# Two of four layer normalisations applied on ScalarE as scale and shift

## The diff under test

For the groups of `x1` and `x2`, VectorE makes a column `shift` = -mean * rstd in place of the application. ScalarE makes x * rstd + shift for each tile, and then, after a wait for `norm_ready`, the high halves as before.

```diff
+        shift = sb("shift", 4)
...
+        shift_ready = Signal(sem("shift_ready"), NORMS[:7])
...
# ScalarE
+            def apply(norm, srcs):
+
+                act.wait_ge(shift_ready.sem, shift_ready.at(norm))
+                i = stat_slot(norm)
+                for k, (t, src) in enumerate(zip(norm[1], srcs)):
+                    ins = nc.scalar.activation(tiles_of(xres, t), src, ACT.Identity, bias=shift[:, i + k:i + k + 1], scale=rstd[:, i + k:i + k + 1])
+                ins.then_inc(norm_ready.sem, norm_ready.one(norm))
+
             def x1_hi(norm):
+                apply(norm, [tiles_of(stage, t) for t in norm[1]])
                 act.wait_ge(dh_ready.sem, dh_ready.at(NORMS.index(norm)))
                 act.wait_ge(norm_ready.sem, norm_ready.at(norm))
...
             def x2(g):
                 norm = ("x2", (2 * g, 2 * g + 1))
+                apply(norm, [tiles_of(ytmp, t % 4) for t in norm[1]])
                 act.wait_ge(norm_ready.sem, norm_ready.at(norm))
...
# VectorE
-            def apply(norm, srcs):
+            def offset(norm):
 
                 dve.wait_ge(rstd_ready.sem, rstd_ready.at(norm))
                 i = stat_slot(norm)
-                for k, (t, src) in enumerate(zip(norm[1], srcs)):
-                    ins = nc.vector.tensor_scalar(tile_(xres, t), src, mv[:, 2 * (i + k):2 * (i + k) + 1], rstd[:, i + k:i + k + 1], ALU.subtract, ALU.mult)
-                ins.then_inc(norm_ready.sem, norm_ready.one(norm))
+                n = len(norm[1])
+                m = mv[:, 2 * i:2 * (i + n)].rearrange("p (t k) -> p t k", k=2)[:, :, 0]
+                nc.vector.scalar_tensor_tensor(out=shift[:, i:i + n], in0=m, scalar=-1.0, in1=rstd[:, i:i + n], op0=ALU.mult, op1=ALU.mult)\
+                    .then_inc(shift_ready.sem, shift_ready.one(norm))
...
-            apply(NORMS[0], [tile_(stage, t) for t in NORMS[0][1]])
+            offset(NORMS[0])
...
-                apply(NORMS[k], [tile_(stage, t) for t in NORMS[k][1]])
+                offset(NORMS[k])
                 make_h(k - 1)
                 x1_split(NORMS[k])
...
             def x2_apply(g):
                 norm = ("x2", (2 * g, 2 * g + 1))
                 x2_invert(g)
-                apply(norm, [tile_(ytmp, t % 4) for t in norm[1]])
+                offset(norm)
```

## The computation

```python
def _layernorm(x, axis=-1, eps=1e-05):
    m = jnp.mean(x, axis=axis, keepdims=True)
    v = jnp.var(x, axis=axis, keepdims=True)
    return (x - m) / jnp.sqrt(v + eps)
...
# L0: relu([x, (adj @ x) / deg] @ W.T)
# L1: Ah = adj + eye; dh = rsqrt(Ah.sum(-1)); relu((dh * Ah * dh.T) @ x @ kernel + bias)
# L2: two hypergraph convolutions on (adj != 0), with a relu and a layer norm between
# L3: three products with adj and weights, relu after the first two
x = _layernorm(x + _L0_gnn_ref(x, adj, L0_gnn_W), axis=-1)
x = _layernorm(x + _L1_gnn_ref(x, adj, L1_gnn_kernel, L1_gnn_bias), axis=-1)
x = _layernorm(x + _L2_gnn_ref(...), axis=-1)
x = _layernorm(x + _L3_gnn_ref(...), axis=-1)
```

## The kernel as it stood

| what | value |
|---|---|
| median of 3 runs | 263.42 us (263.03 to 263.65) |
| profiled execution, its time | 263.49 us |
| its span, slowest core (5) | 261.7 us |
| spans of the 8 cores | 258.4 to 261.7 us |
| TensorE matmul busy | 247.4 us, 95% |
| VectorE busy | 153.7 us, 59% |
| ScalarE busy | 82.1 us, 31% |
| granted TensorE clock, core 5 | 1.000 |

### Profiler output for the unedited kernel

How to read it: one execution, slowest core, us unless ns; L and a number is a source line. 1 busy time by engine, 2 the same in 40 slices (tenths; PEclk the granted TensorE clock), 3 DMA queues, 4 the chain that set the end, 5 groups by cost and what they waited for, 6 DMA issues and landing times.

```text
span 261.7 us, 4197 instructions; the slowest of 8 cores (258.4 to 261.7 us)
## 1 busy us (share of the span) xinstructions
PE 247.4 (95%) x1656; PEld 228.2 (87%) x1656; DVE 153.7 (59%) x407; ACT 82.1 (31%) x173; POOL 28.3 (11%) x38
## 2 busy tenths in 40 slices
PE   2599999998989999999999999999999999999993
PEld 2499999877979988888899999988888988899993
DVE  2467469998789785248883197987234411152344
ACT  4469204228121250115553032112038311240000
POOL 0000000000000000011245020244800000000120
PEclk9999999999999999999999999999999999999999
DMA  5999999500020000000000000000000000000112
GB/s 117 282 291 348 329 321 341 174 4 0 0 80 3 1 3 0 0 3 0 0 0 3 4 0 3 0 0 3 0 0 0 3 0 0 1 3 0 44 41 80
DMA packets 9556, 16.21 MB, mean 62 GB/s; under 512 B 960, under 2 KB 4672, under 8 KB 9536
## 3 DMA queue, kind: packets, MB, share of 16 engines
q1 hardware_dynamic: 9536, 15.94, 19.7%
HBM read 14.89 MB, written 1.05 MB: 61 GB/s over the span
## 4 chain that ended last, share of the span: by engine, by line
PE 82%; DVE 11%; DMA 3%; issue 2%; ACT 2%; SPq 1%; DVEq 0%; ACTq 0%
PE banks L453 63%; PE banks L663 6%; DMA xT_raw<-xT_dram 3%; PE banks L585 2%; PE banks L586 2%; PE banks L667 2%; DVE stats L989 2%; PE banks L518 1%; PE banks L519 1%; PE banks L520 1%; DVE xres L1021 1%; PE banks L639 1%; DVE stage L1095 1%; DVE Q_lo L939 1%; DVE stage L1084 1%
## 5 line engine op out<-in xcount | busy, mean ns | idle before, releaser
L453 PE MATMUL banks<-A_hi,slab 128*128 128x512 f32 x128 | 40.0, 391 | 0.0
L453 PEld LDWEIGHTS banks<-A_hi,slab 128*128 128x128 f32 x128 | 24.0, 188 | 5.5 <-DVE slab L937 0.3
L453 PE MATMUL banks<-W_hi,Q_hi 128*128 128x256 f32 x64 | 20.5, 321 | 7.9 <-DVE Q_lo L1062 4.6
L453 PE MATMUL banks<-A_lo,slab 128*128 128x512 f32 x64 | 24.9, 390 | 0.0
L760 ACT ACTIVATE std<-mv,eps 128x2 f32<-128x2 f32 (+2 forms) x24 | 7.1, 295 | 53.1 <-DVE mv L999 53.0
L453 PE MATMUL banks<-slab,A_hi 128*128 128x256 f32 x128 | 23.1, 283 | 0.0
L453 PEld LDWEIGHTS banks<-W_hi,Q_hi 128*128 128x128 f32 x64 | 13.7, 215 | 8.3 <-DVE Q_lo L1062 4.6
L1410 POOL TENSOR_SCALAR stage<-stage,negm,rstd 128x512 f32<-128x512 f32 x8 | 6.2, 769 | 131.2 <-DVE rstd L1014 131.2
L453 PEld LDWEIGHTS banks<-slab,A_hi 128*128 128x128 f32 x128 | 20.0, 192 | 0.0
L1410 POOL TENSOR_SCALAR xres<-ytmp,negm,rstd 128x256 f32<-128x256 f32 x14 | 10.7, 771 | 85.1 <-DVE rstd L1014 85.1
L453 PE MATMUL banks<-W_lo,Q_hi 128*128 128x256 f32 x64 | 19.7, 307 | 0.0
(11 more groups left out here) (155 smaller groups left out, 663.2 us busy)
## 6 DMA issues: line engine op xcount, KB each, us to landing
A_raw<-adjT_dram SPq DMA_DIRECT2D x16, 256.0 KB, 8.8
slab_raw<-adj_dram SPq DMA_DIRECT2D x8, 512.0 KB, 13.9
W_raw<-weights_dram SPq DMA_DIRECT2D x9, 256.0 KB, 14.4
xres<-x_dram SPq DMA_DIRECT2D x1, 1024.0 KB, 14.1
xT_raw<-xT_dram SPq DMA_DIRECT2D x3, 256.0 KB, 7.0
out_dram<-xres SPq DMA_DIRECT2D x3, 256.0 KB, 2.1
rows_sb<-rows_dram SPq DMA_DIRECT2D x1, 640.0 KB, 9.3
ytmp<-diag_dram SPq DMA_DIRECT2D x1, 512.0 KB, 8.1
```

The source lines that it names most:

```text
L453: mm = nc.tensor.matmul(o, s, v, start=(start and i == 0), stop=(stop and i == len(passes) - 1), skip_group_check=True)
```

## Measured

Slower: a run takes 1.6% more time than it did.

The changed kernel took 267.36 us (median; 266.64 to 267.87) against 263.23 us before: the ratio is 1.016, 95% interval 1.0133 to 1.0187, about 4.1 us slower. In a second set of runs the ratio was 1.0164 (1.0074 to 1.0253). Executions in which the cores of one die ran at a lower clock throughout are left out of all medians and means. The spans grew on every core: averaged over the executions each core took 262.9 to 264.5 us after and 258.9 to 260.1 us before. Over all cores the mean was 263.8 us after and 259.5 us before (259.5 both in the traced execution and in 19 others of the kernel before), 4.3 us more.

What follows compares the result with a forecast made beforehand. The prediction took TensorE to bound the kernel, waiting around the change for the normalisation chain up to A_lo; 1.2 us (first normalisation) plus 0.85 (second) made 2.05 us slower, 265.4 us, range 264.3 to 266.4.

Steps and rivals of the forecast that it cites:

- The chain through the first normalisation up to A_lo is what TensorE waits for: Around the change the chain runs through VectorE and ScalarE to A_lo's diagonal part; three groups add 1.2 us in series.
- Two applications on ScalarE take 0.92 us, so each group of two tiles loses 0.4: First normalisation, reciprocal to first high half: about 1.45 us with shift, two ScalarE applications and handovers, against 1.03 before.
- Of the group of four only 0.4 us is left, as VectorE has other work: First normalisation: ScalarE ends applications near 44.1, not starting high halves at 43.40; VectorE meanwhile does beta columns and diagonal.
- In the second normalisation ScalarE applies the first two tiles before it takes the root of the next two: Group 1's root moves from 75.13 to about 76.15; U's low half +0.45 us, bank read +0.85, overlapping: +0.85 in all.
- A delay at A_lo is a delay of the whole, no more: TensorE waits for A_lo's diagonal part, so the first normalisation's 1.2 us delay there counts as a delay of the whole.
- Nothing later absorbs the delay: Later TensorE has no waits that could absorb it; 0.5 us from an earlier low half goes to the next wait.

## Afterwards

### Why the prediction was wrong

The prediction was slower by 2.05 us, at 265.4 us and at most 266.4. The kernel became slower by 4.1 us, at 267.36 us. The direction and the places held, the size did not: one term was priced too low, and one was missing. The main cause of the measured outcome is that TensorE waits 3.1 us longer in three places, 1.9 of it for the diagonal part of A_lo (the low half of the matrix blocks with which it forms U), and that the longest wait, grown from 0.7 to 2.6 us, lets its clock fall on most cores, which adds about 1 us.

- *The chain through the first normalisation up to A_lo is what TensorE waits for.* This held. With only the first normalisation changed the wait was 2.6 us, the kernel took 265.33 us, and the spans of the cores were 2.6 us longer on average. With the whole change, but that diagonal part made one group earlier, the wait for it vanished and the kernel took 264.76 instead of 267.36 us.
- *Two applications on ScalarE take 0.92 us, so each group of two tiles loses 0.4.* This term was too small. It was priced by an activation with one column operand (`dh` as scale), and the application has two (`rstd` as scale, `shift` as bias). ScalarE's forms after the change, from the groups of instructions (busy time, mean ns of one):

```profile
L815 ACT ACTIVATE xres<-ytmp,shift,rstd 128x256 f32<-128x256 f32 x8 | 4.4, 595 | 1.4 <-DVE shift L1034 1.4
...
L741 ACT ACTIVATE Q_hi<-xres,dh 128x256 fp32r<-128x256 f32 x8 | 3.5, 500 | 0.3
...
L741 ACT CAST P_hi<-xres 128x256 fp32r<-128x256 f32 x8 | 2.9, 404 | 0.1
```

  With no column one takes 404 ns (a cast), with one 500, with two 595. Two applications took 1.10 us, 0.18 more than priced, and the stretch from reciprocal to high half grew by 0.55 us instead of 0.4. The Trainium skill, page "ScalarE: Activation LUTs", section "What ACT_TABLE_LOAD costs", says that each operand of one column adds about 93 ns; the trace agrees, with 96 and 95 ns.
- *Of the group of four only 0.4 us is left, as VectorE has other work.* It lost 0.84 us (from this group's root to the next group's 10.42 us, where it was 9.58). That VectorE's other work hides about 0.3 us held: the first high half came 1.13 us later, and 0.84 of it stayed. What failed is the price again: four applications took 2.08 us, where 1.72 was reckoned, and VectorE sat idle for 1.84 us in front of this group's low halves. The three groups gave 1.9 us where 1.2 was forecast.
- *In the second normalisation ScalarE applies the first two tiles before it takes the root of the next two; that delays the low half that TensorE wants for the last part of U by 0.45 us, and the read that frees a bank for it comes 0.85 later, the two overlapping.* The mechanism held: with that root moved ahead, TensorE's wait of 1.6 us for this low half was gone. The size was 1.2 us instead of 0.85: with only the second normalisation changed the kernel took 264.30 us, the spans grew by 1.2 us, the waits by 0.6 and 0.6. Two pairs of applications follow each other there, and 0.18 us more for each makes 0.36, which is this miss.
- *A delay at A_lo is a delay of the whole, no more.* This is the step that was missing a term. Idle TensorE time was counted at its own length, and the matmuls behind it at the speed of before. Behind the 2.6 us wait, the granted clock stood at 1.2 instead of 2.4 GHz on five of eight cores, and the stretch up to the next result took 10.6 to 10.7 us there against 9.15 on the others. With ten matmuls put into the wait, and VectorE and ScalarE unchanged, the clock stayed at 2.4 GHz and the time was 265.71 instead of 267.36 us. The Trainium skill, page "TensorE: Matmul & The Clock Gate", section "What's actually happening", has the clock set by how busy the array was; this pair of runs agrees.
- *Nothing later absorbs the delay.* This held: what the waits and the clock cost shows in the spans, 4.1 of 4.3 us on average.

Reckoned so, the misses add up. Six pairs of applications (two in the group of four, one in each of the next two groups, two in the second normalisation) at 0.18 us more than priced make 1.1 us, and 2.05 + 1.1 is the 3.1 us by which the waits grew; the kernel with the filled wait lies 3.1 us over before (mean of the spans 262.6 against 259.5 us). The clock adds the fourth microsecond. Left open are 0.2 us of the mean, 0.5 us by which the whole exceeds its two halves run alone, and why some cores with the same wait of 2.6 us kept their clock.

### What to carry to other kernels

Moving work from a busy engine to an idle one pays only if it leaves the path that the bottleneck waits on; here VectorE's busy share fell from 59% to 56%, and the path through both engines grew, as two tiles took 1.10 us on ScalarE and 0.75 on VectorE. Price an instruction by a row with the same kinds of operands, not the same shape alone. When a change lengthens one wait of TensorE to the size seen here (2.0 and 2.6 us), allow for matmuls at the lower clock behind it (1.5 us on a core that it hit here), and check the granted clock core by core, because the slowest core of a profile may be one that was spared.

### What the runs showed of the hardware

- The clock fell behind the wait for A_lo (2.6 us, on single cores up to 4.3) on five, four, five and seven of eight cores in four traces (the change, the first normalisation alone, the change repeated, and with one root of the second normalisation moved ahead), behind one wait of 2.0 us on all eight, and behind one of 1.9 us on the one core that had it. Where the waits at these three places were at most 1.6 us, no core showed a fall. A fall behind the 2.6 us wait cost 1.5 us; a core that had waited 3.6 us lost 2.8 (11.92 against 9.14 us).
- Two waits of 1.6 and 0.8 us, with about 5 us of matmuls between them, left the clock alone; one wait of 2.0 us in their place did not, and from A_lo to a read behind both places a core without any other fall took 35.35 us instead of 34.46.
- Ten matmuls of no use put into a wait made the kernel faster, by 1.65 us in the median and 1.1 us in the mean of the spans.
